# A two-pass product with adj: copies of g on two engines, later loads of gamma and beta, gathers in halves

### What does this kernel compute?

```python
h = relu(layernorm(x))
u = par_u[0] * par_u[1] * (diag_u[:, None] * h[:2048] @ W_u) + h[:2048]
i = par_i[0] * par_i[1] * (diag_i[:, None] * h[2048:] @ W_i) + h[2048:]
e = concatenate([u, i])
hh = adj @ (adj.T @ e)
out = x + layernorm(hh) * gamma + beta + h
```

### What was edited?

Of the 16 copies of g in a panel, the 8 that write columns 0 to 31 stay on ScalarE, and the 8 that write columns 32 to 63 go to Pool. Pool issues the loads of gamma and beta after the last group of panel 1 has landed instead of at the start. The first two loads of x (four tiles each) become one. Four of panel 0's gathers are cut into halves of two tiles, the transposes of the next set of x standing between the halves, and the weights of the last set stand one gather earlier. Two more warming matmuls stand in front of the first weights. At the end, the second part's rows of h are copied in halves; the last two output sets are formed from tiles of both column halves, one set for each half of the rows, in other PSUM banks; and some of VectorE's operations on the three early sets change places. Every wait for copies of g becomes a wait for both engines' copies; those lines, and the stores that follow the new output sets, are left out of the diff below.

```diff
 PRE = [(8, 4), (12, 4), (16, 8), (24, 8), (32, 8), (0, 8)]
-X_LOADS = [(8, 4), (12, 4), (16, 16), (32, 8), (0, 8)]
+X_LOADS = [(8, 8), (16, 16), (32, 8), (0, 8)]
 WARM = 7
 ...
-        OUT_TILES = [0, LO, LO + MAIN, LO + PART, LO + MAIN + PART]
+        OUT_TILES = [0, LO, LO + MAIN]
+        LATE_TILES = [[LO + PART + 4 * b, LO + MAIN + PART + 4 * b] for b in range(2)]
         EARLY = 3
         d_early = [bank[b][:, :].rearrange("p (t c) -> p t c", c=d) for b in (6, 4, 5)]
-        d_late = [[bank[b][:, :].rearrange("p (t g c) -> p t g c", g=2, c=d) for b in pair] for pair in ((0, 1), (2, 3))]
+        d_late = [[bank[b][:, :].rearrange("p (t g c) -> p t g c", g=2, c=d) for b in pair] for pair in ((6, 0), (7, 1))]
 ...
                                     pattern=[[-1, P]], channel_multiplier=1).then_inc(ident_ok, 1)
-            pool.dma_start(gam[:], gamma.partition_broadcast(P)).then_inc(ln_in, 16)
-            pool.dma_start(bet[:], beta.partition_broadcast(P)).then_inc(ln_in, 16)
             pool.wait_ge(ident_ok, 1)
 ...
             nc.gpsimd.tensor_scalar(cen2[:, 0:d], ident2[:], -1.0 / d, None, ALU.add).then_inc(cen2_ok, 1)
+            def spread_g(k):
+                pool.wait_ge(g_turned, k + 1)
+                if k >= 2:
+                    pool.wait_ge(p2_done, k - 1)
+                for c in range(2):
+                    for q in range(QUADS):
+                        if k or c or q:
+                            pool.wait_ge(gP_ok, G_COPIES * k + QUADS * c + q)
+                        nc.gpsimd.tensor_copy(g_rep[quad(q), k % 2, OCT * c:OCT * (c + 1), Q:d],
+                                              g_turn[quad(2 * c + 1), :].rearrange("p (s i) -> p s i", i=Q)
+                                              ).then_inc(gP_ok, 1)
+            pool.wait_ge(cen2_ok, 1)
+            spread_g(0)
+            pool.wait_ge(gP_ok, G_COPIES)
+            pool.wait_ge(loaded[1][order(1)[-1]], 16)
+            pool.dma_start(gam[:], gamma.partition_broadcast(P)).then_inc(ln_in, 16)
+            pool.dma_start(bet[:], beta.partition_broadcast(P)).then_inc(ln_in, 16)
             pool.wait_ge(cen2_ok, 1)
 ...
+            pool.wait_ge(cen2_ok, 2)
+            spread_g(1)
+            pool.wait_ge(gP_ok, 2 * G_COPIES)
 ...
                                         ALU.add).then_inc(y_step, 1)
+            pool.wait_ge(y_step, 2 * tiles // LO)
+            for k in range(2, panels):
+                spread_g(k)
 ...
                     for q in range(QUADS):
-                        for a in range(2):
-                            nc.scalar.copy(g_rep[quad(q), k % 2, OCT * c:OCT * (c + 1), Q * a:Q * (a + 1)],
-                                           g_turn[quad(2 * c + a), :].rearrange("p (s i) -> p s i", i=Q)
-                                           ).then_inc(g_ok, 1)
+                        nc.scalar.copy(g_rep[quad(q), k % 2, OCT * c:OCT * (c + 1), 0:Q],
+                                       g_turn[quad(2 * c), :].rearrange("p (s i) -> p s i", i=Q)
+                                       ).then_inc(gA_ok, 1)
 ...
-            def part_rows(part):
-                act.wait_ge(part_done, part + 1)
+            def part_rows(t, size):
+                act.wait_ge(part_done, t // PART + 1)
                 for q in (0, 2):
-                    nc.scalar.copy(hT[:, PART * part:PART * (part + 1), q, :],
-                                   h_main[q][:, PART * Q * part:PART * Q * (part + 1)].rearrange("p (t a) -> p t a", a=Q)
+                    nc.scalar.copy(hT[:, t:t + size, q, :],
+                                   h_main[q][:, Q * t:Q * (t + size)].rearrange("p (t a) -> p t a", a=Q)
                                    ).then_inc(hA_ok, 1)
 ...
                 nc.scalar.copy(hT_lo[:, :, q, :], h_lo[q].rearrange("p (t a) -> p t a", a=Q)).then_inc(hlo_ok, 1)
-            part_rows(0)
+            part_rows(0, PART)
             square(0)
 ...
             root(2)
-            part_rows(1)
+            part_rows(PART, PART // 2)
+            part_rows(PART + PART // 2, PART // 2)
             for b in range(2):
                 act.wait_ge(late_done, b + 1)
-                for i in range(2):
-                    nc.scalar.activation(sq[:, EARLY + i, 4 * b:4 * (b + 1), :], d_late[i][b][:, :, 0, :],
-                                         ACT.Square).then_inc(sq_late[i], 1)
+                for c in range(2):
+                    nc.scalar.activation(sq[:, EARLY + b, 4 * c:4 * (c + 1), :], d_late[c][b][:, :, 0, :],
+                                         ACT.Square).then_inc(sq_late[b], 1)
             root(EARLY)
 ...
-            def part_rows(part):
-                dve.wait_ge(part_done, part + 1)
+            def part_rows(t, size):
+                dve.wait_ge(part_done, t // PART + 1)
                 for q in (1, 3):
-                    nc.vector.tensor_copy(hT[:, PART * part:PART * (part + 1), q, :],
-                                          h_main[q][:, PART * Q * part:PART * Q * (part + 1)].rearrange(
-                                              "p (t a) -> p t a", a=Q)).then_inc(hV_ok, 1)
+                    nc.vector.tensor_copy(hT[:, t:t + size, q, :],
+                                          h_main[q][:, Q * t:Q * (t + size)].rearrange("p (t a) -> p t a", a=Q)
+                                          ).then_inc(hV_ok, 1)
 ...
-            def early_rest(i):
-                t = OUT_TILES[i]
+            def early_scale(i):
                 rows = o_sb[:, i]
 ...
                                         ALU.mult).then_inc(o_step, 1)
+            def early_rest(i):
+                t = OUT_TILES[i]
+                rows = o_sb[:, i]
                 dve.wait_ge(o_step, 2 * i + 1)
 ...
                 scales(EARLY + i)
-                for t in range(LO):
-                    last_of = nc.vector.scalar_tensor_tensor(
-                        out=o_sb[:, EARLY + i, t, :], in0=d_late[i][t // 4][:, t % 4, 1, :],
-                        scalar=rs[:, EARLY + i, t:t + 1], in1=x_sb[:, OUT_TILES[EARLY + i] + t, :],
-                        op0=ALU.mult, op1=ALU.add)
+                for c in range(2):
+                    for t in range(4):
+                        last_of = nc.vector.scalar_tensor_tensor(
+                            out=o_sb[:, EARLY + i, 4 * c + t, :], in0=d_late[c][i][:, t, 1, :],
+                            scalar=rs[:, EARLY + i, 4 * c + t:4 * c + t + 1], in1=x_sb[:, LATE_TILES[i][c] + t, :],
+                            op0=ALU.mult, op1=ALU.add)
                 last_of.then_inc(o_ok, 1)
-            part_rows(0)
+            part_rows(0, PART)
             early_sums(0)
+            early_scale(0)
             early_rest(0)
             early_sums(1)
+            early_sums(2)
+            early_scale(1)
             early_rest(1)
-            early_sums(2)
-            part_rows(1)
+            early_scale(2)
+            part_rows(PART, PART // 2)
+            part_rows(PART + PART // 2, PART // 2)
             early_rest(2)
 ...
-            def gather(k, g):
+            def gather(k, g, part=None):
+                first_t, size = (0, GROUP) if part is None else (part * GROUP // 2, GROUP // 2)
                 pe.wait_ge(loaded[k % 2][g], 16 * (k // 2 + 1))
                     pe.wait_ge(acc_zero, k - 1)
-                for t in range(GROUP * g, GROUP * (g + 1)):
+                for t in range(GROUP * g + first_t, GROUP * g + first_t + size):
                     for c in range(2):
 ...
                                              skip_group_check=True)
-                i.then_inc(p1_done, 1)
+                if part != 0:
+                    i.then_inc(p1_done, 1)
 ...
             pre_transpose(0)
-            keep_clock(2)
+            keep_clock(4)
             pre_weights(0)
 ...
             pre_weights(1)
             pe.wait_ge(e_ok, 1)
-            gather(0, first[0])
+            gather(0, first[0], 0)
             pre_transpose(2)
+            gather(0, first[0], 1)
             pre_weights(2)
             pe.wait_ge(e_ok, 2)
-            gather(0, first[1])
+            gather(0, first[1], 0)
             pre_transpose(3)
+            gather(0, first[1], 1)
             pre_weights(3)
             pe.wait_ge(e_ok, 3)
-            gather(0, first[2])
+            gather(0, first[2], 0)
             pre_transpose(4)
+            gather(0, first[2], 1)
             pre_weights(4)
-            gather(0, first[3])
+            gather(0, first[3], 0)
             pre_transpose(5)
+            gather(0, first[3], 1)
+            pre_weights(5)
             pe.wait_ge(e_ok, 4)
             gather(0, first[4])
-            pre_weights(5)
             gather(0, first[5])
 ...
                 part_step(1, s)
-            pe.wait_ge(hA_ok, 4)
-            pe.wait_ge(hV_ok, 4)
             for b in range(2):
+                pe.wait_ge(hA_ok, 4 + 2 * b)
+                pe.wait_ge(hV_ok, 4 + 2 * b)
                 for t in range(4):
```

(23 more changed lines are left out.)

### What does the profiler show before the change?

One profiled execution on the slowest core, in us unless ns is written; L12 is line 12 of the kernel. 1 busy time (PEld: TensorE's weight loads), 2 busy tenths in 40 slices (PEclk: granted clock), 3 DMA queues, 4 the chain that ended last, 5 costly groups with the idle time before them and its releaser, 6 DMA issues.

```text
span 391.5 us, 12575 instructions
## 1 busy us (share of the span) xinstructions
PE 376.3 (96%) x5900; PEld 227.2 (58%) x5900; DVE 261.8 (67%) x295; ACT 90.8 (23%) x234; POOL 17.9 (5%) x26
## 2 busy tenths in 40 slices
PE   8889999999999999999999999999999999999992
PEld 6556555567545655564565556456555645665871
DVE  6799987607870992597099439908952991696176
ACT  5670600600060042006002300600140051006221
POOL 5000000390000000000000000000000000000000
PEclk9899999999999999999999999999999999999997
DMA  8999993399939966992998499399939957950012
GB/s 248 370 386 387 387 386 137 113 373 386 385 116 391 386 224 227 388 387 84 384 387 300 168 388 387 137 341 387 346 119 390 386 188 274 384 206 2 5 55 82
DMA packets 55803, 108.43 MB, mean 277 GB/s; under 512 B 1886, under 2 KB 4510, under 8 KB 55752
## 3 DMA queue, kind: packets, MB, share of 16 engines
q1 hardware_dynamic: 55520, 107.49, 75.1%
q0 software_dynamic: 192, 0.13, 0.3%
q10 hardware_dynamic: 40, 0.02, 0.0%
HBM read 106.32 MB, written 1.31 MB: 275 GB/s over the span
## 4 chain that ended last, share of the span: by engine, by line
PE 85%; DMA 6%; DVE 5%; SPq 1%; ACT 1%; issue 1%; DVEq 0%
PE bank L535 37%; PE bank L543 32%; PE bank L549 9%; DMA nat<-in_adj 6%; PE bank L658 4%; DVE nat L390 3%; PE bank L525 1%; ACT g_rep L297 1%; SPq L195 1%; DVE e_sb L382 1%; DVE nat L478 1%; SPq L189 1%; PE bank L698 1%; PE bank L688 0%; PE bank L682 0%
## 5 line engine op out<-in xcount | busy, mean ns | idle before, releaser
L390 DVE STREAM_TRANSPOSE nat<-nat 128x2048 f32<-128x2048 f32 x100 | 221.8, 2276 | 102.6 <-PE bank L535 102.6
L535 PE MATMUL bank<-nat,e_sb 128*64 128x256 f32 x1600 | 179.0, 383 | 1.3 <-DMA nat<-in_adj 1.3
L535 PEld LDWEIGHTS bank<-nat,e_sb 128*64 128x64 f32 x1600 | 114.8, 138 | 66.1 <-issue 8.7
L543 PE MATMUL bank<-nat,g_rep 32*64 32x512 f32 x2304 | 139.1, 589 | 0.4 <-ACT g_rep L297 0.4
L297 ACT COPY g_rep<-g_turn 32x256 f32<-32x256 f32 x160 | 64.4, 402 | 265.2 <-DVE g_turn L396 261.4
L543 PEld LDWEIGHTS bank<-nat,g_rep 32*64 32x64 f32 x2304 | 52.9, 131 | 45.8 <-issue 42.5
L549 PE MATMUL bank<-nat,g_rep 32*64 32x256 f32 x1280 | 48.9, 375 | 0.5 <-issue 0.4
L549 PEld LDWEIGHTS bank<-nat,g_rep 32*64 32x64 f32 x1280 | 30.5, 132 | 30.8 <-issue 28.7
L658 PE MATMUL bank<-nat,g_rep 32*64 32x256 f32 x512 | 14.9, 376 | 0.0
L268 ACT ACTIVATE h_sb<-x_sb,nb,rs 128x64 f32<-128x64 f32 x40 | 13.9, 429 | 0.1
L658 PEld LDWEIGHTS bank<-nat,g_rep 32*64 32x64 f32 x512 | 12.0, 131 | 2.3 <-issue 0.4
(11 more groups left out here) (46 smaller groups left out, 57.1 us busy)
## 6 DMA issues: line engine op xcount, KB each, us to landing
nat<-in_adj SPq DMA_DIRECT2D x100, 1024.0 KB, 14.3
result<-nat SPq DMA_DIRECT2D x5, 256.0 KB, 2.1
x_sb<-in_x SPq DMA_DIRECT2D x1, 512.0 KB, 4.2
x_sb<-in_x SPq DMA_DIRECT2D x2, 256.0 KB, 4.6
x_sb<-in_x SPq DMA_DIRECT2D x2, 128.0 KB, 2.3
wts<-in_L_gnn_W_u POOLq DMA_DIRECT2D x2, 16.0 KB, 3.5
wts<-in_L_gnn_W_i POOLq DMA_DIRECT2D x2, 16.0 KB, 4.6
gam<-in_L_gnn_ln_gamma POOLq DMA_DIRECT2D x1, 32.0 KB, 6.1
```

The costliest lines, as they stand in the source:

```text
L390: nc.vector.transpose(a, a).then_inc(turned, 1)
L535: i = nc.tensor.matmul(acc1[k % 2][half(c), :], e_sb[:, t, :], nat[:, k % 2, t, WH * c:WH * (c + 1)], start=(k < 2 and t == GROUP * order( ...
L543: return nc.tensor.matmul(h_main[q][half(c), :], g_rep[quad(q), k % 2, i, :], a, start=(k == 0 and i == 0), stop=False, tile_position=(Q * ...
```

### How long did it take before?

| | |
|---|---|
| profiled execution, time | 393.72 us |
| its span | 391.5 us |
| PE busy | 376.3 us (96%) |
| DVE busy | 261.8 us (67%) |
| ACT busy | 90.8 us (23%) |
| POOL busy | 17.9 us (5%) |
| granted clock of TensorE, 5 to 10, 10 to 15, 15 to 20 us | 1.00, 0.68, 0.98 |
| transpose of one group on DVE (L390), 100 of them | 2276 ns each |
| copy of g on ACT (L297), 160 of them | 402 ns each |
| add on POOL, 128 x 512 (L243), 5 of them | 1276 ns each |

### What was predicted before the run?

The prediction took the kernel as bound by TensorE's gapless matmuls over most of its length, with gains only at the two ends: 394.05 - 2.2 (start) - 0.7 (end) gives about 391.2 us, range 389.6 to 393.6.

### What happened to the run time?

Faster: a run takes 0.76% less time than it did.

The changed kernel takes 391.49 us (median of 9 runs, 390.07 to 394.16) against 394.57 us before (9 runs): a ratio of 0.9924, with a 95% interval of 0.9899 to 0.995, so about 3 us, and between 2 and 4, are gained. The traced executions differ by less, 390.3 us of span against 391.5 us. Three instants divide them: the first scatter, the copies of the last scatter's rows, and the end.

A forecast was written before the change was run, and what follows sets the result against it.

The forecast's parts named there:

- adj comes earlier: Start: late gamma and beta and one x issue less lift DMA to 387 GB/s; adj runs about 1 us earlier.
- What limits the start: Start: transfers are saturated; adj's twelfth group lands at about 40.3 us, its gather ends at 42.2; 2.2 us gained.
- Halved gathers and warming matmuls: Start: halves fill three copy waits (about 2.3 us), warming matmuls save 1.6 us; with earlier adj TensorE is 4-5 us ahead.
- VectorE was to move forward by 2 to 2.5 us: Start: VectorE, full from 18 us on, moves forward by only 2 to 2.5 us.
- Shared copies: Start: the shared copies of g take off the remaining 0.4 us of wait.
- One load of x less: Start: one x issue less, together with late gamma and beta, lifts the DMA rate; adj about 1 us earlier.
- the gain passes through to the panels behind: After the start: panel 2's loads start from TensorE's progress, so the start's gain of 2.2 us should pass through.
- The end: End: half-sized copies save about 0.35 of 0.76 us; one of two sums (1.28 us together) remains; about 0.7 us gained.
- The fear that Pool's copies would hold up VectorE's transposes: Middle: Pool's eight copies per panel delay transposes; 1 us lost in each of eight panels gives about 399 us; slower 0.10.

### Why was the prediction right, and where its steps were off?

The prediction was 391.2 us, by 2.2 us at the start and 0.7 us at the end; 391.49 us was measured, against 394.57 us before. The main cause of the gain is that adj comes earlier, since the loads of gamma and beta no longer stand in its way. Twelve groups of adj are gathered, 16 matmuls each, before the first scatter. In the traces before and after, the weights of the twelfth gather wait for adj and are loaded at 42.30 and 40.98 us: this is 1.32 of the 1.76 us by which the first scatter moved (44.62 to 42.86 us). The other 0.44 us is the time for which the copies of g held the old scatter longer than adj did. Putting the loads of gamma and beta back at the start of the changed kernel, and nothing else, cost 1.04 us at the first scatter (43.90 us). With only the late loads and the shared copies acting at the start it begins at 43.14 us, where the old kernel with two more warming matmuls, also at the full clock, begins it at 44.77 us. In the ten traces of this case, before, after and eight variants, the weights of the twelfth gather are loaded at 42.02 to 42.89 us when gamma and beta are loaded first and at 40.90 to 41.26 us when they are not.

In the old kernel's own trace three limits lay within half a microsecond: adj would have let the scatter begin at 44.18 us, TensorE's row of gathers, waits included, ended at 44.25 us, and the copies of g at 44.49 us. So the full gain needed more than one of them moved.

- What limits the start. The prediction said that TensorE would be able to run ahead but would have to wait for the transfers, and took its sum from the twelfth group of adj. In kind this was right. In the changed kernel adj is ready just when TensorE's own row gets to the twelfth gather: this row alone becomes the limit, by 0.16 us, when the gathers are made whole again, and adj, by 1.04 us, when gamma and beta are loaded first. In size it was off: the group was to land at 40.3 us and the scatter to begin 2.2 us earlier; its weights are loaded at 40.98 us, and the scatter begins 1.76 us earlier. The count of 2.7 us per group from the first landing at 11.5 us puts the old kernel's twelfth group at 41.2 us, but its gather began at about 42.3 us, 2.79 us per group after the first (11.66 us). The late groups do come 2.71 us apart (40.18 and 42.89 us in the old kernel with two more warming matmuls); the first lands ahead of that pace. That adj came 1.32 us earlier and not 1 us made up for part of this.
- Halved gathers and warming matmuls. TensorE was to be 4 to 5 us ahead by these and the earlier adj, 2.3 us of it by the halves. This step failed: its last 112 gather matmuls began only 1.03 us earlier (30.66 instead of 31.69 us). Two more warming matmuls in the old kernel alone brought 1.00 us there (30.69 us). The halves removed three waits of 0.77 us for ScalarE's copies, 2.31 us, and brought 1.79 us of waits for its ReLUs, which the prediction had not seen. Undoing the halves alone moved the first scatter by 0.16 us and undoing the added matmuls alone by 0.37 us; adding the warming matmuls to the old kernel brought nothing at the first scatter (44.77 against 44.62 us), although the clock then held, since adj was waited for all the same.
- VectorE was to move forward by 2 to 2.5 us. It turned g, behind the tenth gather, at 39.96 instead of 41.05 us, so it moved by 1.09 us; in the old kernel with two more warming matmuls it did so at 40.05 us. The copies start from there.
- Shared copies. The prediction gave them the 0.4 us that the scatter waited for them, and 0.44 us is what the traces show. With all of them on ScalarE again the changed kernel waits 0.62 us and starts the scatter 0.66 us later: they count once adj is early.
- One load of x less. It was counted with the DMA's gain. It makes the first set's statistics begin 0.80 us later (3.69 against 2.89 us with two loads), and adj's issue about 0.4 us earlier; with two loads again the first scatter started 0.19 us later.
- That the gain passes through to the panels behind was right as far as it could be followed: panel 2's first load is issued at 71.43 instead of 73.20 us, and a gather that waits for adj at 105.23 us in the old kernel waits for it at 103.42 us.
- The end. 0.7 us was forecast, and it is 0.6 us shorter. The two terms named for it, 0.35 us of the copies and one of two sums that took 1.28 us together, add up to 1.0 and not to 0.7 us. The sum was right: one of 0.69 us stands where two in a row took 1.28 us. The halved copies let the matmuls start 0.28 us sooner (0.63 instead of 0.91 us after the copies), but the last sum now waits for the fourth square where the two sums had begun after the third, and starts 3.42 us after the copies as before. What the halves are worth by themselves no run shows.
- The fear that Pool's copies would hold up VectorE's transposes did not come true: they take 2276 ns with and without them. The Trainium skill, "SBUF — State Buffer", section "Who interferes with whom", has it that a VectorE instruction with at most one input in SBUF, outside the two-port modes, does not contend with GpSimd. The trace agrees for this transpose.

That the medians meet the forecast to 0.3 us is partly luck: the 2.9 us forecast was made of a start taken 0.4 us too large, while the medians differ by 3.1 us, more than the traces account for. What stays open: the measured 3 us (2 to 4) may hold more than the 1.76 and 0.6 us that the traces show at the ends. The middle of single executions varies by up to 2.8 us, and no trace ties that to the change.

### What carries over to other kernels?

Where transfers run without a gap, look for the last group of the stream that the next stage needs, not for the first wait: what helps the engines before it is lost again in its wait. Small loads that nobody needs yet belong behind the stream. And when several limits end within a microsecond, undoing one part of a change tells only what the next limit allows; also put the part alone into the old kernel.

### What did the runs show of the hardware?

- The loads of gamma and beta, 64 KB in all, took 1.08 us of all 16 DMA engines, though 64 KB are 0.17 us at the 387 GB/s of adj. In the three traces with these loads at the start Pool's queue took 8.3 to 10.1% of 13.2 us, in the seven others 1.7 to 2.1%. The weights' loads, 128 packets and 0.07 MB in the same queue, took 1.9% of 13.2 us, 0.25 us. These shares are sums of packet times, which can overlap (adj's alone came to 105.3% of 36 to 44 us after the change). Why the one costs four times the other no run shows.
- The dip of TensorE's clock to half around the first gather (granted clock of 12 to 13 us 0.50, which is 1.2 of 2.4 GHz) is not fixed by the program. With two warming matmuls it came in two of four traces, with the same instructions up to the first gather in one that had it and one that had not; with four it came in none of six. The Trainium skill, "TensorE: Matmul & The Clock Gate", section "What's actually happening", notes that the number of matmuls at the lower clock in the warm-up of one kernel varies from run to run. No trace here shows that number; what varies between these traces is a dip some 12 us into the kernel. That four are enough is shown by six executions only.
- A copy of 32 x 256 takes Pool 397 ns and ScalarE 402 ns.
